# Macaron block on one core: opening fillers, register loads and combine weights moved in the FFN, first attention projections moved ahead of the barrier

### Which function is being tuned?

```python
def ffn(x):                      # 16 experts of width 128, top 2, and a shared one of width 256
    flat = x.reshape(1024, 256)
    logits = flat @ router_w.T
    topk = top_k(logits + router_bias, 2)
    w = softmax(logits)[topk]; w = w / w.sum()
    out = sum(w_e * ((silu(flat @ Wu[e]) * (flat @ Wg[e])) @ Wd[e]) for e in topk)
    return out + silu(flat @ Su[0]) * (flat @ Sg[0]) @ Sd[0]

def attn(x):                     # 16 heads; semantic width 64, geometric width 64, value width 128
    qs, ks, v = x @ wq_sem, x @ wk_sem, x @ wv
    qg, kg = rope(x @ wq_geo), rope(x @ wk_geo)
    g = sigmoid(gate_logit)      # one per head
    s = g * qs @ ks.T / 8 + (1 - g) * qg @ kg.T / 8
    return (softmax(causal(s)) @ v) @ wo

x = x + 0.5 * ffn(layernorm(x))
x = x + attn(layernorm(x))
x = x + 0.5 * ffn(layernorm(x))
```

### What was edited?

- The opening issues 14 filler matmuls for 20, and one group of three fewer.
- VectorE hands out the gather's sources ahead of the table of passed experts.
- TensorE loads 6 of the 31 block registers ahead of the loop and 5 more in each of five iterations; the second unit's down product comes before the loop.
- VectorE computes the combine weights and the gates inside the block loop, in iterations 3 to 11.
- The first FFN's end makes the V projections, S of both halves and the rotation of half 1 ahead of the barrier, and the first of four geo moves; the attention block no longer makes them.
- At the end of attention, VectorE makes the last low part ahead of the scaling, and TensorE the last output projection ahead of the transposes.

```diff
@@ -26,10 +26,11 @@
 NEXP = NSH + NE
 WCOLS = 2 * KD * F + D
 NB = 2 * N // P + NE - 1
-BUSY_HEAD, BUSY_STATS, BUSY_ROUTE, BUSY_TAIL, BUSY_HALF = 20, 3, 7, 5, 12
+BUSY_HEAD, BUSY_STATS, BUSY_ROUTE, BUSY_TAIL, BUSY_HALF = 14, 3, 7, 5, 12
 W_GROUP, EARLY_GROUPS = 2, 3
 HOT = NB + 1
 SLOTS = 8
+FIRST_REGS, MORE_REGS = 6, 5
 PAIRS = SLOTS // 2
 
 
...
@@ -286,6 +288,18 @@
             pe.matmul(out, hi, self.norm.xh[:, k, cols], start=(k == 0), stop=False)
             pe.matmul(out, hi, self.norm.xl[:, k, cols], start=False, stop=False)
             last = pe.matmul(out, lo, self.norm.xh[:, k, cols], start=False, stop=(k == KD - 1))
+        last.then_inc(self.m_ready, 1)
+
+    def project_values(self, pe, c, out):
+        for j in range(2):
+            t = 2 * c + j
+            for k in range(KD):
+                cols = slice(t * P, (t + 1) * P)
+                hi, lo = (self.wv[:, part, k * 2 * DV:(k + 1) * 2 * DV] for part in (HI, LO))
+                here = out[:, j * 2 * DV:(j + 1) * 2 * DV]
+                pe.matmul(here, self.norm.xh[:, k, cols], hi, start=(k == 0), stop=False)
+                pe.matmul(here, self.norm.xh[:, k, cols], lo, start=False, stop=False)
+                last = pe.matmul(here, self.norm.xl[:, k, cols], hi, start=False, stop=(k == KD - 1))
         last.then_inc(self.m_ready, 1)
 
     def geo_out(self, act, half, which, out):
...
@@ -567,6 +584,7 @@
                 sp.wait_ge(stored, 16 * NT)
             if start is not None:
                 start.next_loads(sp)
+                start.geo_move(sp, 0, 0)
 
         @block.gpsimd
         def _(pool):
@@ -605,6 +623,8 @@
             if start is not None:
                 pool.wait_ge(x_updated, NT)
                 start.rope(pool, 0)
+                for which in range(2):
+                    start.geo_low(pool, 0, which)
 
         @block.scalar
         def _(act):
@@ -683,17 +703,20 @@
                         for b in range(KD):
                             start.norm.high(act, b)
                     start.norm.tile_root(act, t)
-                    if t == 5:
-                        for which in range(2):
-                            start.geo_out(act, 0, which, chunk_bank(("X", 0, which)))
+                    if t in (4, 5):
+                        start.geo_out(act, 0, t - 4, chunk_bank(("X", 0, t - 4)))
+                    if t == 6:
+                        start.sem_high(act, 0, 0, chunk_bank(("S", 0, 0)))
                 act.activation(start.warm[:], start.s_sem[:, 0:1], ACT.Exp)
-                start.sem_high(act, 0, 0, chunk_bank(("S", 0, 0)))
                 for b in range(KD, 2 * KD):
                     start.norm.high(act, b)
                 start.sem_high(act, 1, 0, chunk_bank(("S", 1, 0)))
                 start.geo_high(act, 0, 0)
                 for which in range(2):
                     start.geo_out(act, 1, which, chunk_bank(("X", 1, which)))
+                start.geo_high(act, 0, 1)
+                for is_k in range(2):
+                    start.sem_high(act, is_k, 1, chunk_bank(("S", is_k, 1)))
 
         @block.vector
         def _(dve):
@@ -791,10 +814,10 @@
             hot_rows(0)
             hot_rows(1)
             product(0)
+            dve.wait_ge(inverse_ready, 1)
+            dve.tensor_copy(sources[:], inverse[:, 0:NB]).then_inc(sources_ready, 1)
             step(dve.tensor_tensor(passed[:], ends[0:1, 1:NE + 1].unsqueeze(1).broadcast_to([1, NB, NE]),
                                    block_iota[0:1, :].unsqueeze(2).broadcast_to([1, NB, NE]), ALU.is_le))
-            dve.wait_ge(inverse_ready, 1)
-            dve.tensor_copy(sources[:], inverse[:, 0:NB]).then_inc(sources_ready, 1)
             rest(0)
             product(1)
             step(dve.tensor_reduce(owner[:], passed[:], X, ALU.add))
@@ -805,18 +828,6 @@
             step(dve.tensor_reduce(top[:], logit[:], X, ALU.max))
             dve.tensor_tensor(prob[:], logit[:], over_experts(top[:]), ALU.subtract).then_inc(exp_in, 1)
             add_shared(0)
-            dve.wait_ge(exp_ready, 1)
-            for k in range(TOPK):
-                last = dve.tensor_tensor(placed[:, k, :, :], pick[:, k, :, :], prob[:], ALU.mult)
-            step(last)
-            step(dve.tensor_reduce(picked[:], placed[:], X, ALU.add))
-            step(dve.tensor_tensor(ksum[:], picked[:, 0, :], picked[:, 1, :], ALU.add))
-            step(dve.reciprocal(ksum[:], ksum[:]))
-            for k in range(TOPK):
-                last = dve.scalar_tensor_tensor(cw[:, k, :], picked[:, k, :], 0.5, ksum[:], ALU.mult, ALU.mult)
-            step(last)
-            if start is not None:
-                start.gates(dve)
 
             def product_block(j):
                 dve.wait_ge(b_silu_ready, j + 1)
@@ -845,6 +856,22 @@
                     hidden_out(i)
                 if 0 <= i - 1 and (i - 1) % 2 == 1:
                     result_out(i - 1)
+                if i == 3:
+                    dve.wait_ge(exp_ready, 1)
+                    for k in range(TOPK):
+                        last = dve.tensor_tensor(placed[:, k, :, :], pick[:, k, :, :], prob[:], ALU.mult)
+                    step(last)
+                if i == 5:
+                    step(dve.tensor_reduce(picked[:], placed[:], X, ALU.add))
+                if i == 7:
+                    step(dve.tensor_tensor(ksum[:], picked[:, 0, :], picked[:, 1, :], ALU.add))
+                    step(dve.reciprocal(ksum[:], ksum[:]))
+                if i == 9:
+                    for k in range(TOPK):
+                        last = dve.scalar_tensor_tensor(cw[:, k, :], picked[:, k, :], 0.5, ksum[:], ALU.mult, ALU.mult)
+                    step(last)
+                if i == 11 and start is not None:
+                    start.gates(dve)
 
             for n in (2, 3):
                 product(n)
@@ -853,6 +880,9 @@
                 if t == 4:
                     add_shared(1)
                     dve.wait_ge(shared_added, 4)
+                    if start is not None:
+                        for b in range(KD):
+                            start.norm.low(dve, b)
                 dve.wait_ge(y_gathered[t], 16 * TOPK)
                 dve.scalar_tensor_tensor(x[:, t, :], rows[:, TOPK * t, :], cw[:, 0, t:t + 1], x[:, t, :], ALU.mult, ALU.add)\
                    .then_inc(half_added, 1)
@@ -866,16 +896,14 @@
                         start.norm.tile_scaled(dve, t - 1)
                     if t == 3:
                         start.norm.tile_scaled(dve, t)
-                    if t == 4:
-                        for b in range(KD):
-                            start.norm.low(dve, b)
             if start is not None:
                 start.norm.tile_scaled(dve, NT - 1)
+                dve.wait_ge(start.gate_ready, 1)
+                start.sem_low(dve, 0, 0, chunk_bank(("S", 0, 0)))
                 for b in range(KD, 2 * KD):
                     start.norm.low(dve, b)
-                dve.wait_ge(start.gate_ready, 1)
-                for is_k in range(2):
-                    start.sem_low(dve, is_k, 0, chunk_bank(("S", is_k, 0)))
+                start.sem_low(dve, 1, 0, chunk_bank(("S", 1, 0)))
+                start.rope(dve, 1)
 
         @block.tensor
         def _(pe):
@@ -890,8 +918,6 @@
                 pe.wait_ge(norm.stats_done, NT - 2)
                 keep_busy(7, BUSY_STATS)
                 pe.wait_ge(norm.stats_done, NT)
-                keep_busy(7, BUSY_STATS)
-                pe.wait_ge(norm.veps_ready, 1)
                 keep_busy(7, BUSY_STATS)
             else:
                 keep_busy(7, BUSY_HALF)
@@ -977,9 +1003,16 @@
 
             pe.wait_ge(w_at_ready, 1)
             w_regs = [pe.alloc_register(f"{name}_w_at{j}") for j in range(NB)]
-            pe.load(w_regs, w_at[0:1, 0:NB])
-            w_of = [pe.snap(r, min_val=0, max_val=(NE - 1) * WCOLS) for r in w_regs]
+            pe.load(w_regs[0:FIRST_REGS], w_at[0:1, 0:FIRST_REGS])
+            w_of = [pe.snap(r, min_val=0, max_val=(NE - 1) * WCOLS) for r in w_regs[0:FIRST_REGS]]
+            project_down(1)
             pe.wait_ge(prod_done, 2)
+
+            def more_registers():
+                lo = len(w_of)
+                hi = min(lo + MORE_REGS, NB)
+                pe.load(w_regs[lo:hi], w_at[0:1, lo:hi])
+                w_of.extend(pe.snap(r, min_val=0, max_val=(NE - 1) * WCOLS) for r in w_regs[lo:hi])
 
             def tokens_in(j):
                 pe.wait_ge(rows_loaded[j % SLOTS], 16 * (j // SLOTS + 1))
@@ -1018,10 +1051,10 @@
             for i in range(-2, NB + 1):
                 if i + 2 < NB:
                     tokens_in(i + 2)
-                if i == -2:
-                    project_down(1)
                 if 0 <= i + 1 < NB:
                     up_gate_block(i + 1)
+                if i >= 0 and len(w_of) < NB:
+                    more_registers()
                 if 0 <= i < NB:
                     hidden_back(i)
                 if 0 <= i - 1:
@@ -1042,20 +1075,26 @@
```

(91 more changed lines are left out.)

### What does the profiler show before the change?

One profiled execution on the slowest core, in us unless ns is written; L12 is line 12 of the kernel. 1 busy time (PEld: TensorE's weight loads), 2 busy tenths in 40 slices (PEclk: granted clock), 3 DMA queues, 4 the chain that ended last, 5 costly groups with the idle time before them and its releaser, 6 DMA issues. The chain is left out here.

```text
span 732.9 us, 11791 instructions
## 1 busy us (share of the span) xinstructions
PE 661.1 (90%) x3882; PEld 564.6 (77%) x3882; DVE 482.9 (66%) x1289; ACT 394.7 (54%) x884; POOL 290.7 (40%) x259
## 2 busy tenths in 40 slices
PE   9789967799899999989989999998998998969990
PEld 5578844578788889879879888987987987768870
DVE  6644457746857757776785775776778677854444
ACT  4444423565747647566674774765657554345430
POOL 1265264474334325436434432443643000066325
PEclk9799997899999999999999999999999999989995
DMA  8856541233303033031230312303113000856724
GB/s 310 330 140 148 110 145 36 57 87 72 71 32 72 8 94 72 1 101 23 52 101 1 73 28 73 73 1 101 42 33 72 1 1 30 317 178 174 132 94 143
DMA packets 36747, 66.50 MB, mean 91 GB/s; under 512 B 5904, under 2 KB 17040, under 8 KB 36560
## 3 DMA queue, kind: packets, MB, share of 16 engines
q1 hardware_dynamic: 32176, 53.42, 24.8%
q0 software_dynamic: 4512, 12.33, 8.2%
HBM read 37.68 MB, written 11.27 MB: 67 GB/s over the span
## 5 line engine op out<-in xcount | busy, mean ns | idle before, releaser
L1392 ACT ACTIVATE at_probs<-at_S,at_low 128x128 f32<-128x128 f32 (+7 forms) x128 | 95.2, 744 | 43.4 <-DVE at_low L1523 43.2
L1534 DVE TENSOR_TENSOR at_pt<-at_TR,at_pt 128x512 fp32r<-128x512 f32 (+1 forms) x192 | 100.5, 551 | 21.7 <-ACT at_pt L1401 19.3
L1523 DVE CUSTOM_DVE_ANT_0 at_S<-at_S,st_mask 128x128 f32<-128x128 f32 (+7 forms) x128 | 96.3, 752 | 5.3 <-PE at_S L1635 5.0
L1401 ACT ACTIVATE at_pt<-at_TR 128x512 fp32r<-128x512 f32 (+1 forms) x192 | 86.9, 489 | 23.6 <-PE at_TR L1666 23.0
L1666 PE MATMUL at_TR<-all_consts,at_probs 128*128 128x128 f32 x576 | 84.4, 274 | 13.4 <-DVE at_pt L1534 8.5
L585 POOL DMA_INDIRECT f_rows<-xn_dram,f_sources x62 | 59.4, 958 | 74.0 <-DVE f_sources L797 44.2
L1666 PEld LDWEIGHTS at_TR<-all_consts,at_probs 128*128 128x128 f32 x576 | 66.7, 140 | 22.5 <-issue 16.7
L211 POOL TENSOR_TENSOR st_rot<-st_rot,st_cs 128x512 f32<-128x512 f32 x15 | 19.3, 1286 | 158.8 <-ACT st_x L1415 149.2
L1633 PE MATMUL at_S<-all_qk 128*128 128x512 f32 (+1 forms) x192 | 72.7, 379 | 2.7 <-issue 1.5
L1351 POOL TENSOR_TENSOR st_rot<-st_rot 128x512 f32<-128x512 f32 x28 | 35.5, 1289 | 80.2 <-ACT st_rot L1434 80.2
L1635 PE MATMUL at_S<-all_qk 128*128 128x512 f32 (+1 forms) x192 | 67.1, 349 | 0.0
(11 more groups left out here) (233 smaller groups left out, 1738.3 us busy)
## 6 DMA issues: line engine op xcount, KB each, us to landing
all_qk<-st_rot SPq DMA_DIRECT2D x120, 128.0 KB, 2.4
un_w_routed<-in_w_ffn SPq DMA_DIRECT2D x16, 768.0 KB, 11.2
y_dram<-f_rows SPq DMA_DIRECT2D x30, 256.0 KB, 2.5
st_raw_qk<-in_w_qk SPq DMA_DIRECT2D x9, 512.0 KB, 3.6
st_raw_vo<-in_w_v SPq DMA_DIRECT2D x8, 256.0 KB, 3.0
st_raw_vo<-in_w_o SPq DMA_DIRECT2D x8, 256.0 KB, 3.0
f_w_raw<-in_w_ffn SPq DMA_DIRECT2D x4, 384.0 KB, 4.5
xn_dram<-f_rows SPq DMA_DIRECT2D x3, 512.0 KB, 7.8
```

Source lines behind the costliest of these rows:

```text
L1392: act.activation(probs_of(i, n), scores_of(i, n), ACT.Exp, bias=low[:, i % 4:i % 4 + 1], scale=-1.0, accum_out=total[:, i % 4:i % 4 + 1]). ...
L1401: act.activation(pt_cells(HI, i // QT, kt0, n, i % QT), TR[:, (BATCH[i] + c) % 2, 0:n, :], ACT.Copy)\
L1523: dve.tensor_tensor_reduce(scores_of(i, n), scores_of(i, n), mask[:, N - n:N], 1.0, 3.0e38, ALU.add, ALU.min, low[:, i % 4:i % 4 + 1]).the ...
L1534: dve.tensor_tensor(pt_cells(LO, i // QT, kt0, n, i % QT), TR[:, (BATCH[i] + c) % 2, 0:n, :], pt_cells(HI, i // QT, kt0, n, i % QT).bitcas ...
```

### What were the times without the change?

| what | value |
| --- | --- |
| time, median of 3 runs | 735.81 us (734.73 to 736.84) |
| the profiled execution | 734.61 us, span 732.9 us |
| TensorE busy (PE) | 661.1 us, 90% of the span |
| VectorE busy (DVE) | 482.9 us, 66% |
| ScalarE busy (ACT) | 394.7 us, 54% |
| GpSimd busy (POOL) | 290.7 us, 40% |
| the tokens' blocks of the first FFN | from about 34.6 to 90.6 us |
| end of the first FFN's block, start of attention | about 134.7 and 136.1 us |
| start of the second FFN's block | about 623 us |

### What did the forecast say?

TensorE was taken to bound the long middle and most of each block loop, with gains at three seams where it waits: 0.8 + 3.8 + 3.6 - 2.5 + 1.0 + 0.7 = 7.4 us, so 728.4 us, range 723.5 to 733.5.

### Faster or slower?

Faster: a run takes 1.2% less time than it did.

The changed kernel takes 728.31 us, the median of five runs (725.71 to 729.11), against 735.81 us. Against the runs of the kernel before on the same chip the ratio is 0.9877, with a 95% interval of 0.9855 to 0.9899. The profiled execution took 728.31 us, its span 726.6 us.

A forecast was written before the change was run, and what follows sets the result against it.

The forecast's parts named there:

- Opening: Kernel's opening: with nine fillers fewer, TensorE's transposes follow the scales that feed them; about 0.8 us gained.
- Start of the loops: Block loops' start: down product fills idle time, combine weights a half idle VectorE; 3.8 us first FFN, 3.6 second.
- The charge for the loop: Inside both block loops: 25 registers load in five parts and VectorE's groups may delay a product; 2.5 us lost.
- Barrier: First FFN's end: projections and rotation move ahead; barrier nearly 4 us later, scores start about where they did; 1.0 us gained.
- End of attention: Attention's end: the reordered last output projection gives 0.7 us.

### Why the total was right and most of its terms were not

The time, 728.31 us, is the 728.4 us of the prediction, and that is luck in good part: the terms are not those that were summed, and their errors cancelled. The prediction gave 5.7 us to the FFN parts (opening 0.8, loops 3.8 and 3.6, less 2.5 for register parts and VectorE's groups) and 1.7 us to the parts around attention. Measured alone, the FFN parts give 4.0 us (ratio 0.9945, 0.9924 to 0.9967) and the parts around attention 4.9 us (0.9933, 0.991 to 0.9955); the whole change gives 9.1 us by its ratio (0.9877, 0.9855 to 0.9899) and 7.5 us by its medians.

Six more kernels were measured beside the kernel before and the changed one. Three are the kernel before with a part of the change: only the parts around attention, only the new order at the first FFN's end, only the FFN parts. Three are the changed kernel with one part taken back: the opening fillers back, all 31 registers loaded at once, the combine weights ahead of the loop. Each left one trace.

**The main cause that a run isolates is the order at the end of the first FFN: 2.8 us (ratio 0.9962, 0.9947 to 0.9977), with nothing moved across the barrier.** In the kernel before, VectorE waited 2.61 us for the square root of tile 6, because ScalarE had it queued behind two reads of TensorE's projections, and those ran at the lower clock (0.50 from 119 to 123 us). The change spreads these reads over the tiles, starts the projections after the fourth transpose, and makes the low parts of half 0 before VectorE waits for gathered rows; no run separates these three. The wait for the square root is gone in all six kernels with the new order. It is the order that makes it and the clock that lengthens it: in the kernel with only the FFN parts the old order stands, TensorE's clock was up again from 119 us on, and the wait is still 1.62 us. The stretch from the first stats to the low parts of half 1, without its wait for gathered rows, is 25.95 and 24.72 us in the two kernels with the old order and 22.4 to 23.1 us in the six with the new one. The square roots wait although their input is there: they start at 123.88 us, right after the read at 123.30 us, and the wanted input was written by 119.2 us.
**Opening: the step was too large.** The prediction read 0.8 us from transposes that ended 1.06 us behind the scales. The transposes ended 0.35 us sooner, and the sources came at 28.98 us against 28.64. With all fillers back the changed kernel took 729.82 us (ratio 0.9906, 0.9883 to 0.9929), not apart from the change. A gain from the opening is not shown. The prediction has no term for handing out the sources first: in the second FFN, at a granted clock of 0.91 to 0.92, the cast comes 19.85 to 19.92 us after the block's start instead of 20.35 and 20.36, and the addresses come 0.2 us later.

**Start of the loops: the size in the second FFN came with the clock's help, and the reason was wrong.** The prediction said that the first transpose back would come 3.6 us sooner there. From the cast of the sources it is 12.36 to 9.17 us, 3.2 us, but the granted clock in that stretch was 0.72 before and 0.81 after. The changed kernel with its opening fillers back has the same code in the second FFN, a granted clock of 0.69 and 10.86 us. At a like clock the gain is thus 1.5 us. The prediction took the 3.34 us ahead of the first tokens for idle time that the down product could fill, and the profile's row puts it to the gather. In the second FFN that time was the load of the 31 registers: from the written addresses to TensorE's next work it is 3.62 to 3.63 us in the three kernels that load them ahead of the tokens, and 3.55 us where all are loaded ahead of the down product, which needs no gather. In the first FFN it is 3.82 us in the kernel before, but 5.17 and 5.72 us in the two others with the old start, so there the gather did end last in those. The change gained 0.65 us in the first FFN in its trace (13.34 to 12.69), where 3.8 us were forecast; the granted clock was 0.74 before and 0.61 after, and at 0.65 and 0.66 the old start took 14.66 and 15.21 us, so at a like clock the gain is about 2 us.

**The charge for the loop was too small.** 2.5 us were charged for both loops. The first thirteen transposes back span 1.6 us more in the first FFN (19.23 to 20.84) and 2.5 in the second (19.21 to 21.72), 4.1 us together. All of it is the register parts: loading all 31 at once, with the combine weights still inside the loop, gave 19.10 us in both, and putting the weights back ahead of the loop left 21.46 and 21.44 us. But the register parts show no loss either, since what they cost in the loop they save ahead of it: 728.19 us (ratio 0.9884, 0.9851 to 0.9917) with all at once, 728.31 us in parts.

**Barrier: the scores start about where they did, as forecast, and what the moves gain comes behind them.** The prediction said that the barrier would come nearly 4 us later against the rest, because it then waits for the rotation, and that the scores would therefore start about where they did. From the low parts of half 1 to the first work behind the barrier it is 11.2 us in the changed kernel (124.39 to 135.61) and was 8.1 (128.02 to 136.08), 3.2 us more, and VectorE is at the rotation until 134.62 us. Of the geo moves, three of the four are issued behind the barrier, and not half. From the low parts of half 1 the scores come after 16.3 to 16.5 us in the three kernels without the moves and 15.6 to 17.2 us in the five with them; which of the two goes with TensorE's clock (from 127 to 131 us, while X and S of half 1 are projected, it was granted 1.00 in the changed kernel, which has 15.62, and 0.57 and 0.66 in two of those with 17.1 to 17.2). That the moves bring the first scores nearer is thus not shown. They pay behind them: from the first scores to the last stats inside attention it is 470.9 to 471.8 us without and 469.6 to 470.0 with, at a granted clock of 0.99 to 1.00 in all eight. That the scores of the change start 4.5 us sooner (140.01 against 144.53) comes mostly from ahead of the low parts (124.39 against 128.02 us). The moves' own share of the time is the difference of 4.9 and 2.8 us plus what the end of attention lost, and the intervals of these two (3.3 to 6.6, 1.7 to 3.9) leave it open how large it is.

**End of attention: the wrong side.** 0.7 us were to be gained by the last output projection ahead of the transposes. From the last group of stats to the second FFN it is 7.53 us in the three kernels with the old order and 7.90 to 7.93 in the five with the new one: 0.4 us lost. In the kernel before ScalarE's high parts, which need the transposes, were done at 620.92 us, and VectorE's last adds, at 622.69, were what the next block (622.97) waited for:

```profile
619.83 1.09 ACT L196 ACTIVATE all_xh<-at_S 128x512 fp32r<-128x512 f32 x2 [1.22 <-PE at_S L189]
...
621.03 1.66 DVE L1544 SCALAR_TENSOR_TENSOR all_x<-at_M,at_inv,all_x 128x256 f32<-128x256 f32 x4 [1.14 <-PE at_M L1635]
```

In the changed kernel the adds end at 616.82 us, but the high parts only at 617.51, and the next block starts at 617.79:

```profile
615.17 1.65 DVE L1578 SCALAR_TENSOR_TENSOR all_x<-at_M,at_inv,all_x 128x256 f32<-128x256 f32 x4
615.36 1.04 PE L190 MATMUL at_S<-all_consts,st_rot 128*128 128x128 f32 x8
616.43 1.08 ACT L197 ACTIVATE all_xh<-at_S 128x512 fp32r<-128x512 f32 x2 [3.41 <-PE at_S L190]
617.79 0.21 POOL L591 MEMSET f_ones<- 128x128 bf16 x1 [41.08 <-POOLq L1234]
```

What stays open is where the 4.0 us of the FFN parts come from. The net of the two loops in the traces is small: over the first thirteen blocks of the second FFN 31.57 us before, 30.89 in the changed kernel, and 32.28 with its fillers back, at a clock like that of the kernel before. The two traced executions differ by less than the medians, too: 733.07 us with only the FFN parts against 734.61, that is 1.5 us. In that pair of traces 2.8 us are gained at the first FFN's end, whose code these parts do not touch: the wait for gathered rows at the fourth tile is 0.20 us instead of 1.74, the one for the square root 1.62 instead of 2.61, and the granted clock of the stretch 0.93 instead of 0.82. The wait for gathered rows is 1.21 to 1.74 us in the three kernels with the old start of the FFN and 0 to 1.06 in the five with the new one; whether the change or chance makes that was not settled.

### What carries over to other kernels?

Before pricing a move into idle time, find out what fills that time: an idle stretch that the profile puts to a DMA held a register load that no row shows, and what was taken out of it came back inside the loop. A small instruction that another engine waits for (here a square root of 128 x 1) belongs ahead of the reads of slow results in an in-order queue; with the order around it this was worth 2.8 us. Put the granted clock beside each stretch before two traces are compared: the same code differed by 1.7 us in one stretch of 11 us. When the order at the end of a phase is changed, check every engine that the barrier waits for: the one that was hidden before may now end last.

### What did the runs show of the hardware?

- Registers that TensorE loads from a tensor in SBUF cost about 0.1 us each. This is an estimate from the two kernels that load 31 and 6 ahead of the down product: 31 take at most 3.55 us (0.115 each), and 25 more than 6 take at least (3.55 - 1.24) us (0.09 each). They are in no busy row; the time shows as idle, put to "issue" or to whatever semaphore came last.
- Five registers loaded between matmuls inside a loop lengthen a step of 1.63 us by up to 1 us (to 2.17 and 2.62 us), although the program puts the next block's matmuls ahead of them.
- The granted clock of the same code stands at different levels at the same place. Three kernels whose opening is the same, to the instruction, handed out the sources at 28.64, 28.30 and 28.14 us; the four with the changed opening at 27.29, 27.53, 28.27 and 28.98. In the second FFN the same code took 9.17 us at a granted clock of 0.81 and 10.86 us at 0.69. The Trainium skill, page "TensorE: Matmul & The Clock Gate", section "What's actually happening", states that how far a kernel runs before the clock rises changes from run to run. A single trace is thus good to 1 or 2 us in a stretch where the clock moves, and only steps at a full clock (1.63, 7.53, 7.91 us here) repeat to 0.05 us.
